# Two attentions in one program: the second one's opening put in one order with its maxima, and its rows centred by a product

**Trace summary.** The page is one execution under the profiler, slowest core; times in us unless marked ns, Lnnn a source line. Parts: engine busy times, 40 slices in busy tenths (PEclk is TensorE's granted clock), DMA queues, the critical chain, the costliest instruction groups (busy, mean ns, idle before and its releaser), DMA issues. The chain is left out here.

```text
span 1334.8 us, 27843 instructions; the slowest of 8 cores (1329.4 to 1334.8 us)
## 1 busy us (share of the span) xinstructions
PE 1251.7 (94%) x10700; PEld 707.8 (53%) x10700; DVE 975.8 (73%) x1936; ACT 824.3 (62%) x1439; POOL 198.4 (15%) x253
## 2 busy tenths in 40 slices
PE   5898799999999999999779899999999999999999
PEld 3676477777777777777441233333333333323444
DVE  5687477777877778777349798798988888624663
ACT  7565466767776667776340466666666766777442
POOL 1122322323223223231233000000000000000000
PEclk9899999999999999999695799999999999989999
DMA  7687996777775867762162000000000000001000
GB/s 219 203 292 288 235 229 169 170 178 183 171 190 149 195 166 181 181 162 63 37 164 95 1 1 7 1 7 7 0 8 1 20 0 19 7 1 31 7 6 13
DMA packets 116655, 135.37 MB, mean 101 GB/s; under 512 B 30930, under 2 KB 113153, under 8 KB 114985
## 3 DMA queue, kind: packets, MB, share of 16 engines
q1 hardware_dynamic: 111532, 127.54, 36.1%
q10 hardware_dynamic: 4992, 6.06, 1.7%
HBM read 41.34 MB, written 24.69 MB: 49 GB/s over the span
## 5 line engine op out<-in xcount | busy, mean ns | idle before, releaser
L1744 DVE TENSOR_REDUCE maxima_of_parts<-max_ps 128x1 f32<-128x448 f32 x686 | 383.7, 617 | 51.7 <-PE max_ps L1602 44.8
L1800 ACT ACTIVATE weights<-s_ps 128x768 f32<-128x768 f32 (+1 forms) x400 | 308.8, 823 | 147.4 <-PE s_ps L1617 146.9
L1602 PE MATMUL max_ps<-k_stack,q_stack 96*128 96x448 bf16 (+1 forms) x728 | 237.1, 378 | 3.5 <-DVE maxima_of_parts L1744 3.4
L1183 ACT ACTIVATE probs<-minus_logits,minus_max 128x784 f32<-128x784 f32 x196 | 185.2, 945 | 57.7 <-DVE minus_max L1076 57.7
L1076 DVE CUSTOM_DVE_ANT_1 minus_logits<-logits_ps,bias_table 128x784 f32<-128x784 f32 x196 | 189.4, 967 | 40.7 <-PE logits_ps L950 40.6
L1617 PE MATMUL s_ps<-q_stack,k_stack 99*128 99x384 bf16 (+1 forms) x800 | 197.7, 334 | 6.7 <-ACT weights L1800 5.9
L837 DVE COPY probs_turned<-turned_ps 128x512 f32<-128x512 f32 x196 | 135.5, 691 | 71.8 <-PE turned_ps L974 71.8
L1630 PE MATMUL sums_ps<-weights,values 128*32 128x384 f32 (+1 forms) x1600 | 175.8, 511 | 0.7 <-ACT weights L1800 0.3
L974 PE MATMUL turned_ps<-identity_w,probs 128*128 128x128 f32 x1176 | 164.3, 276 | 1.0 <-ACT probs L1183 0.7
L1602 PEld LDWEIGHTS max_ps<-k_stack,q_stack 96*128 96x128 bf16 (+1 forms) x728 | 66.6, 97 | 170.6 <-DVE maxima_of_parts L1744 133.7
L974 PEld LDWEIGHTS turned_ps<-identity_w,probs 128*128 128x128 f32 x1176 | 134.3, 141 | 27.1 <-issue 18.7
(11 more groups left out here) (227 smaller groups left out, 1457.1 us busy)
## 6 DMA issues: line engine op xcount, KB each, us to landing
k_window_stack<-k_window_parts SPq DMA_DIRECT2D x288, 196.0 KB, 4.1
samp<-scratch_samples SPq DMA_DIRECT2D x46, 288.0 KB, 3.0
scratch_samples<-samples_sb SPq DMA_DIRECT2D x2, 3528.0 KB, 13.5
scratch_samples<-parts_then_samples SPq DMA_DIRECT2D x2, 3528.0 KB, 13.1
samp<-scratch_samples_end SPq DMA_DIRECT2D x46, 108.0 KB, 3.5
k_stack<-w SPq DMA_DIRECT2D x42, 112.0 KB, 2.3
scratch_samples_end<-samples_sb SPq DMA_DIRECT2D x2, 1764.0 KB, 8.9
patch<-in_patches SPq DMA_DIRECT2D x3, 1152.0 KB, 18.6
```

The source lines that it names most:

```text
L1183: act.activation(prob[:, n % 2, g], logit[:, g], ACT.Exp, bias=least[:, n % 2, g:g + 1], scale=-1.0, accum_out=den[:, n % END, g:g + 1]).t ...
L1602: last = pe.matmul(bank[size * place_of:size * place_of + size, 0:ROWT], qs[u][0:KD, j, first:first + size], ks[u][0:KD, j, keys], start=T ...
L1744: dve.tensor_reduce(most[:, half, i, kc:kc + 1], bank[:, 0:ROWT], AX.X, ALU.max).then_inc(max_out, 1)
L1800: act.activation(prob[:, k % RING, :, 0:width], sps[s % 2][:, :, 0:width], ACT.Exp, scale=float(HC ** -0.5)).then_inc(weights_ok, 1)
```

**Starting point.**

| | before |
|---|---|
| median of 3 runs | 1340.04 us |
| fastest and slowest run | 1337.06 and 1535.55 us |
| time of the profiled execution | 1336.96 us |
| span in its profile, slowest core | 1334.8 us |
| spans of the 8 cores | 1329.4 to 1334.8 us |
| TensorE busy | 1251.7 us (94%) |
| VectorE busy | 975.8 us (73%) |
| ScalarE busy | 824.3 us (62%) |

**Task.**

```python
x = x + deformable_window_attention(group_norm(x))      # 49 windows of 8x8 queries, 784 sampled keys each, 8 heads of 16
t = tokens(x)                                           # (4, 3136, 128)

# the second attention, on rows whose mean over 128 channels is taken away
n = (t - mean(t, -1)) / sqrt(var(t, -1) + 1e-5)
q, k, v = n @ Wq, n @ Wk, n @ Wv                        # 8 heads of 16
t = t + softmax(q @ k.T / sqrt(16)) @ v @ Wo + bo

t = t + top2_of_8_experts(layer_norm(t))
```

**Modification.** Four things are done. The tokens are centred by a product with identity less mean, and ScalarE squares the result out of PSUM and copies it to SBUF, where VectorE subtracted. The opening is one list, the same for all engines: key products first with the query product one place earlier, two maxima after each product from the sixth on, then value products, query products and five maxima in turn. The first logits stand ahead of the second transposition. The second group from the end of the windows is finished between the steps of the last window. A square root of a constant is taken at the start on ScalarE.

```diff
--- before.py
+++ after.py
@@ -1053,12 +1053,16 @@
                     step(n)
                 for i in range(LATE, PARTS):
                     weigh(NW - 2, i)
+                assert len(late) == 6 and late[3] == (len(groups) - 1, 0)
                 turn(NW - 1, 0)
+                finish(*late[0])
                 for i in range(PARTS):
                     if i + 1 < PARTS:
                         turn(NW - 1, i + 1)
                     weigh(NW - 1, i)
-                for x in late:
+                    if i in (0, 3):
+                        finish(*late[1 + i // 3])
+                for x in late[3:]:
                     finish(*x)
 
             @block.vector
@@ -1155,10 +1159,14 @@
                 dve.wait_ge(kept.bias_in, PAIRS * DMA)
                 for n in range(NW):
                     step(n)
-                for i in range(0, PARTS, 2):
+                copy(NW - 1, 0)
+                scale(NW - 1)
+                finish(*late[1])
+                for i in range(2, PARTS, 2):
                     copy(NW - 1, i)
-                scale(NW - 1)
-                for x in late:
+                    if i == 2:
+                        finish(*late[2])
+                for x in late[3:]:
                     finish(*x)
 
             @block.scalar
@@ -1235,31 +1243,30 @@
                 for n in range(NW):
                     step(n)
                 copy_weighted(len(groups) - 2)
+                copy_scales(len(groups) - 2)
                 for i in range(1, PARTS, 2):
                     copy(NW - 1, i)
-                for group, stage in late:
-                    if stage == 0:
-                        if groups[group][-1] == NW - 1:
-                            copy_weighted(group)
-                        copy_scales(group)
+                copy_weighted(len(groups) - 1)
+                copy_scales(len(groups) - 1)
 
 
 class Weights:
 
 
-    LOADS = 6
+    LOADS = 7
 
     def __init__(self, nc, stack, sems):
         m = Memory(nc, stack)
         self.half = m.sb("own_half", [C, SHARES])
         self.mean = m.sb("mean_of_channels", [C, C])
+        self.centring = m.sb("centring", [C, C])
         self.quarter = m.sb("quarter_rows", [C, 4, C])
         self.wqk = m.sb("wqk", [C, 2, C])
         self.wv = m.sb("wv_full", [C, C])
         self.loaded = sems("weights_in")
 
     def load(self, sp, d):
-        for dst, src in ((self.half[:], "own_half"), (self.mean[:], "mean_of_channels"), (self.quarter[:], "quarter_rows"),
+        for dst, src in ((self.half[:], "own_half"), (self.mean[:], "mean_of_channels"), (self.centring[:], "centring"), (self.quarter[:], "quarter_rows"),
                          (self.wqk[:, 0], "wq_full"), (self.wqk[:, 1], "wk_full"), (self.wv[:], "wv_full")):
             sp.dma_start(dst, d[src]).then_inc(self.loaded, DMA)
 
@@ -1301,7 +1308,9 @@
 
 
         KEY_ORDER = (0, 3, 4, 1, 2, 5, 6)
-        products = [("k", n) for n in range(4)] + [("q", 0)] + [("k", n) for n in range(4, KEY_TILES)] + [("q", i) for i in range(1, QTILES)]
+        FIRST_KEYS = 3
+        products = [("k", n) for n in range(FIRST_KEYS)] + [("q", 0)] + [("k", n) for n in range(FIRST_KEYS, KEY_TILES)] + \
+                   [("q", i) for i in range(1, QTILES)]
         product = {what: p for p, what in enumerate(products)}
 
         def key_of(kt):
@@ -1377,6 +1386,7 @@
         rest = m.sb("rest_of_maxima", [C, 2, TILES])
         negp = m.sb("maxima_parts", [C, 2, TILES, 3], BF16)
         eps = m.sb("eps_c", [C, 1])
+        root_set = m.sb("root_set", [C, 1])
 
 
         before = prob[:].rearrange("p r h w -> p (r h w)")
@@ -1432,7 +1442,24 @@
 
 
         START = place["turn", 0, 1] + 1
-        plan = [("max", k) for k in range(START)] + [("logits", 0, s) for s in range(2)]
+        AMONG, BETWEEN = 2, 5
+
+
+        opening, opened = [], 0
+        for p in range(KEY_TILES + 1):
+            opening.append(("product", p))
+            if p > FIRST_KEYS + 1:
+                opening += [("max", k) for k in range(opened, opened + AMONG)]
+                opened += AMONG
+        for i in range(KEY_TILES):
+            opening.append(("values", i))
+            if i < QTILES - 1:
+                opening.append(("product", KEY_TILES + 1 + i))
+            opening += [("max", k) for k in range(opened, opened + BETWEEN)]
+            opened += BETWEEN
+        opening += [("max", k) for k in range(opened, START - 1)]
+        assert opened < START - 1 and every[START - 1] == ("turn", 0, 1)
+        plan = [("logits", 0, 0), ("max", START - 1), ("logits", 0, 1)]
         ahead = START
         for g in range(NB):
             follows = g + 1 < NB
@@ -1525,7 +1552,7 @@
                     if n >= 2:
 
                         pe.wait_ge(normed, n - 1)
-                    pe.matmul(mean_ps[n % 2][:, 0:ROWT], mean[:], t[:, columns(n)], start=True, stop=True).then_inc(mean_mm, 1)
+                    pe.matmul(mean_ps[n % 2][:, 0:ROWT], weights.centring[:], t[:, columns(n)], start=True, stop=True).then_inc(mean_mm, 1)
 
                 def variances(n):
 
@@ -1543,6 +1570,7 @@
                     part = ROWT // 4
                     pe.wait_ge(inverted, n + 1)
                     pe.wait_ge(centred, n + 1)
+                    pe.wait_ge(squared, n + 1)
                     for i in range(4):
                         last = pe.matmul(mean_ps[n % 2][:, part * i:part * i + part], quarter[:, i], std[:, n % 2], start=True, stop=True)
                     last.then_inc(spread_mm, 1)
@@ -1638,23 +1666,29 @@
                 for n in range(2):
                     variances(n)
                 spread(0)
-                for p, (what, n) in enumerate(products):
-                    multiply(p)
+                for step, i in opening:
+                    if step == "max":
+                        maxima(i)
+                        continue
+                    if step == "values":
+                        values(i)
+                        continue
+                    multiply(i)
+                    what, n = products[i]
                     if what == "k":
                         if n + 2 < KEY_TILES:
                             mean_of(n + 2)
                         if n + 1 < KEY_TILES:
                             spread(n + 1)
-                        values(n)
                         if n + 2 < KEY_TILES:
                             variances(n + 2)
                 pe.wait_ge(ones_in, DMA)
+                pe.wait_ge(val_out, KEY_TILES)
+                pe.wait_ge(rest_ok, len(products))
                 for what, *which in plan:
                     if what == "max":
                         maxima(*which)
                     elif what == "logits":
-                        if which == [0, 0]:
-                            pe.wait_ge(val_out, KEY_TILES)
                         logits(*which)
                     elif what == "sums":
                         sums(*which)
@@ -1663,14 +1697,6 @@
 
             @block.vector
             def _(dve):
-                def centre(n):
-                    dve.wait_ge(mean_mm, n + 1)
-                    if n >= 2:
-
-                        dve.wait_ge(squared, n - 1)
-                        dve.wait_ge(normed, n - 1)
-                    dve.tensor_tensor(xc[n % 2], t[:, columns(n)], mean_ps[n % 2][:, 0:ROWT], ALU.subtract).then_inc(centred, 1)
-
                 def invert(n):
                     dve.wait_ge(rooted, n + 1)
                     dve.reciprocal(std[:, n % 2], std[:, n % 2]).then_inc(inverted, 1)
@@ -1716,24 +1742,17 @@
                     dve.tensor_copy(qs[u][KD:KM, 2 * half:2 * half + 2, start:end],
                                     rows[:, beyond:beyond + 2 * (end - start)].rearrange("p (j t) -> p j t", j=2)).then_inc(max_out, 1)
 
-                for n in range(2):
-                    centre(n)
                 invert(0)
                 norm(0)
-                for p, (what, n) in enumerate(products):
-                    if what == "k" and n + 1 < KEY_TILES:
-                        invert(n + 1)
-                    rest_of(p)
-                    if what == "k":
-                        if n + 2 < KEY_TILES:
-                            centre(n + 2)
-                        if n + 1 < KEY_TILES:
-                            norm(n + 1)
-                for x in steps:
+                following = iter(steps)
+
+                def step_of_maxima():
+
+                    x = next(following)
                     what, g, half, *which = x
                     if what == "split":
                         split(g, half, which[0])
-                        continue
+                        return -1
                     k = place[x]
                     bank = xps[k % MAXBANKS]
                     dve.wait_ge(max_mm, k + 1)
@@ -1742,6 +1761,21 @@
                     else:
                         i, kc = which
```

(41 more changed lines are left out.)

**Predicted.** Three stages in a row leave engines idle, the largest paced by VectorE's maxima alone; savings 8.5 + 1.5 + 2 + 3.5 + 2 = 17.5 us, from 1340 to 1321 us with the disturbed run left out of before, range 1312 to 1330.

**Effect.** Faster: a run takes 1.2% less time than it did.

| | before | after |
|---|---|---|
| median of 20 runs | 1339.53 us | 1323.79 us |
| fastest run | 1336.37 us | 1321.95 us |
| ratio to before, 95% interval | | 0.9876 (0.9842 to 0.9909) |
| time of the profiled execution | 1336.96 us | 1325.89 us |
| span in its profile, slowest core | 1334.8 us | 1323.8 us |

The kernel is 1.2% faster, 1324 us where 1321 us was forecast, inside the range.

A forecast was written before the change was run, and what follows sets the result against it.

The forecast's parts named there:

- What bounds the stretch: Before the second attention's first logits: VectorE's maxima, 0.53 us each, set the pace; about 16 leaving the tail save 8.5 us.
- Why not all 41: Among the projections: VectorE's in-order queue stops five maxima behind each query product awaiting a transfer, so some 6 + 10 fit.
- Value products moved behind the keys, and VectorE without centring: Opening of the second attention: value products moved behind the keys and centring taken off VectorE give 1.5 us more.
- Table load and a pass of centring: Start of the second attention: the 1.28 us table load and one centring pass leave the chain, 2 us.
- The windows' end: End of the window attention: turning the first full group in among the last windows saves 3.5 us of 4.6 us.
- The first logits ahead of the second transposition: Second attention's first logits: they no longer wait for the second transposition, where TensorE idles 1.97 us; 2 us saved.
- The way to the other side: Key products: TensorE without value products falls to its lower clock, doubling 20 us; about 1341 us; no chance given for this.

**Why the prediction held, and where its terms were off.**

The main cause of the gain, about half of it, is that 16 of the 84 maxima ahead of the second attention's first logits now run while VectorE used to be idle between the projections. With the maxima alone moved forward in the kernel of before it took 1332.76 us, 0.9958 of the time before or 5.6 us less, and the stretch from the first key product to the first transposition 79.2 us instead of 86.6; the whole change has 78.5. With every maximum put back behind the projections, and the rest of the change kept, the kernel took 1340.07 us, as before (1339.53); but that loss is not the maxima's alone, since the value products behind the last query product, bare without them, left VectorE idle for 9.6 us. The rest of the gain lies at the windows' end (3.1 us), in the start of the second attention up to its first key product (2.4) and at the first logits (1.7). Lengths of stages are medians over the cores, and where core 4 is named its trace was read.

- **What bounds the stretch** (the forecast: VectorE, one maximum every 0.53 us). Right. From the last query's subtraction to the first transposition core 4 took 45.2 us before and 37.1 us after, 8.1 us less; 16 x 0.53 is 8.5. The way from the first key product to that subtraction did not change, 41.8 and 41.9 us. The forecast of 16 maxima by then, 6 among the key products and 10 behind queries, was met exactly. The other 25 of the 41 moved ones bring nothing by coming early, since VectorE is busy there with stops of no more than 0.2 us; what they do is hide the value products behind the last query product.
- **Why not all 41** (the forecast: the five maxima of a round stop behind a query product that waits for a transfer). The limit was right, its reason wrong. In the changed kernel one of the 24 copies in the query rounds of the eight cores waited for a transfer, and none of core 4's. The rounds took 4.60 us because VectorE's subtraction stood ahead of the maxima and waited 1.38 us for product and copy, while TensorE's product stood behind the five maxima of the round before. With the subtraction two maxima later the rounds took 3.8 us and the kernel 1321.79 us. The rounds of 4.60 us stretched the way from the second to the fourth query product from 6.9 to 9.3 us; in return the last query's subtraction came 2.05 us behind its product on core 4, where it had come 4.4 us behind, as its copy had waited for a transfer. With no maxima in the opening the copies waited for transfers again, 2.14 us for the last.
- **Value products moved behind the keys, and VectorE without centring: 1.5 us.** This step failed. With the value products back at their exact place the kernel took 1322.14 us, with the centring back on VectorE 1323.49 us, next to 1323.79: neither moved the time by more than the noise. The stretch from the first key product to the first transposition gave 8.1 us where 8.5 + 1.5 = 10 were counted. Key products pace each other through TensorE, ScalarE and VectorE every 3.7 us. With the value product gone TensorE waits 0.70 us for the squares in such a step, and the value product had filled that time.
- **Table load and a pass of centring: 2 us.** Measured 2.4. With the centring put back 2.0 of them stay, so the early table load is, by what is left over, the main part; it was not tried alone. The earlier end of the windows is not the cause, since with that end as before the stretch from the first mean product to the first key product stays at 7.4 us. The Trainium skill, ScalarE: Activation LUTs, section "What ACT_TABLE_LOAD costs", states about 1283 ns for the load, with a drain of some 1380 ns on top. The load agrees with the trace, 1.28 us; a drain of that size doesn't show, as before the change the root began 0.01 us behind the load and the load 0.02 us behind the square ahead of it, and here the measurement decides.
- **The windows' end: 3.5 us.** Measured 3.1; with that part alone undone the time was 1326.17 us. On core 4 it is 2.9 us: about 2.0 us are the group finished inside the last window, and 0.9 us the last group, whose projection fell from 1.12 to 0.66 us. TensorE's granted clock was 1.00 over that group, where it had been 0.50. Five of the eight cores show this shorter projection, and three still took 1.1 us.
- **The first logits ahead of the second transposition: 2 us.** Measured 1.7 from the first transposition to the first sums (9.6 to 7.8 us); in the kernel of before with the maxima alone, which lacks this part, it stayed at 9.6. The logits wait 0.25 us for VectorE where they stood behind an idle of 1.97 us.
- **The way to the other side** (TensorE without the value products falls to its lower clock among the key products, 1341 us). It didn't happen: the clock was 1.00 there with 16.55 us of work in 22 us.

The sum was 17.5 us, the stages give 15.3. The term that was mis-sized is the stretch from the first key product to the first transposition, by 1.9 us. The other three missed by 0.3 to 0.4 us each, and one of these was too small, so they partly cancel.

**What to carry to other kernels.**

When one engine paces a stage alone, count how much of its work fits ahead of the last thing that the stage before really ends with; work moved past that point shortens nothing, but can cover what would otherwise be bare. In in-order queues a wait belongs behind work that is ready: two maxima done ahead of the waiting subtraction took 0.8 us out of each round. A product that moves by one position can leave the slack it was hidden in: the value product cost up to 0.9 us a key step behind the variances, and ahead of them 0.6 us over five steps.

**What the runs showed of the hardware.**

The clock of TensorE made a bare piece of work twice as dear. With no maxima in the opening, the last three value products took 2.07, 2.07 and 2.27 us, the first of them after an idle of 2.88 us, at a granted clock of 0.51. The one ahead of that idle took 1.05 us, and among maxima in the changed kernel the same three took 1.06, 1.06 and 1.20 us. The Trainium skill, TensorE: Matmul & The Clock Gate, section "Part 1: The HAM clock gate", states that the clock has two levels, 1.2 and 2.4 GHz. By that rule the trace agrees, since 2.07 over 1.05 is 1.97.

A table load still sits in the chain of the changed kernel: ScalarE idles for 27.21 us, and then loads the table for the first exponentials only when the first logits are there.

```profile
732.65 1.28 ACT L1836 ACT_TABLE_LOAD   x1 [27.21 <-PE s_ps L1645]
733.95 0.81 ACT L1836 ACTIVATE weights<-s_ps 128x768 f32<-128x768 f32 x1
```

An early exponential like the early root might take it out; that was not tried.
